# 20 pairs of samples beside the Householder steps in place of 21, with 14 steps for each of the pairs 11 to 19

## The edit

The table GROUPS is changed, and with it what is derived from it. The number of steps stays at 254: 128 beside pairs 0 to 10 as before, and the other 126 as 9 times 14 in place of 7 times 12 and 3 times 14. WITH_STEPS goes from 21 to 20 and FIRST_ROUND from 23 to 22; the loop of pairs with nothing beside them, which ran over pairs 24 to 29, runs over pairs 23 to 29. The total of 32 pairs and the two pairs between the last step and the joins stay.

```diff
         GROUPS = [(0, 1, 11, 0.54), (1, 2, 11, 0.54), (2, 3, 11, 0.54), (3, 4, 11, 0.54), (4, 6, 12, 0.54),
-                  (6, 8, 12, 0.54), (8, 10, 12, 0.54), (10, 11, 12, 0.54), (11, 14, 12, 0.54), (14, 18, 12, 0.54),
-                  (18, 21, 14, 0.54)]
+                  (6, 8, 12, 0.54), (8, 10, 12, 0.54), (10, 11, 12, 0.54), (11, 14, 14, 0.54), (14, 17, 14, 0.54),
+                  (17, 20, 14, 0.54)]
         WITH_STEPS = GROUPS[-1][1]
...
         FIRST_ROUND = WITH_STEPS + 2
```

## The computation

```python
# layer 0: B = 64 samples, N = F = 256; all float32
h = relu(layernorm(x))
w = adj * adj
h = relu(w @ (h @ W1)); h = relu(w @ (h @ W2)); x = x + w @ (h @ W3)      # 256->512->1024->256
# layer 1
h = relu(layernorm(x))
deg = adj.sum(0) + adj.sum(1) - diag(adj)
_, U = eigh(d_inv_sqrt[:, None] * (diag(deg) - adj) * d_inv_sqrt[None, :])   # 256 x 256
agg = einsum('mn,bnd->bmd', U.T, h)
x = x + einsum('nm,bmd->bnd', U, relu(agg @ V1 + b1) @ V2 + b2)
```

## Where the time went without the edit

| | before |
|---|---|
| median of 3 runs | 2367.04 us |
| the profiled execution's own time | 2365.93 us |
| its span in the trace | 2364.1 us |
| TensorE (PE) busy | 2297.2 us, 97% |
| VectorE (DVE) busy | 2011.3 us, 85% |
| ScalarE (ACT) busy | 1104.8 us, 47% |
| GpSimd (POOL) busy | 1103.9 us, 47% |
| chain that ended last | PE 72%, DVE 15%, ACT 4%, issue 4%, POOL 3% |

### Profiler output for the unedited kernel

One profiled execution on the slowest core, in us unless ns is written; L12 is line 12 of the kernel. 1 busy time (PEld: TensorE's weight loads), 2 busy tenths in 40 slices (PEclk: granted clock), 3 DMA queues, 4 the chain that ended last, 5 costly groups with the idle time before them and its releaser, 6 DMA issues.

```text
span 2364.1 us, 44376 instructions
## 1 busy us (share of the span) xinstructions
PE 2297.2 (97%) x11052; PEld 1881.5 (80%) x11052; DVE 2011.3 (85%) x10270; ACT 1104.8 (47%) x2582; POOL 1103.9 (47%) x1780
## 2 busy tenths in 40 slices
PE   5999999999999999999999999999999998999999
PEld 3778777777788777777877778887788887889998
DVE  6999999999999888777788889799999997447776
ACT  3454554545555444544444444444444443244554
POOL 4445454444455555555444465445555444243332
PEclk9999999999999999999999999999999999999999
DMA  2000000000000000000000000000000001014443
GB/s 101 28 28 10 27 19 27 27 28 27 28 27 14 24 27 27 28 18 27 27 28 27 27 27 27 27 10 27 27 27 27 27 27 36 18 50 138 132 133 108
DMA packets 90009, 89.82 MB, mean 38 GB/s; under 512 B 5376, under 2 KB 89088, under 8 KB 89856
## 3 DMA queue, kind: packets, MB, share of 16 engines
q1 hardware_dynamic: 89856, 88.23, 11.7%
HBM read 54.66 MB, written 33.55 MB: 37 GB/s over the span
## 4 chain that ended last, share of the span: by engine, by line
PE 72%; DVE 15%; ACT 4%; issue 4%; POOL 3%; SPq 0%; DMA 0%; POOLq 0%; ACTq 0%; DVEq 0%
PE ps L1462 57%; PE ps L1640 10%; PE ps L1376 2%; DVE A L878 2%; POOL hid2T L522 2%; DVE A L882 2%; DVE xrow_sb L887 1%; ACT squares L616 1%; PE ps L1650 1%; ACT root_s L618 1%; DVE prods L915 1%; ACT hid2T L676 1%; PE ps L1587 1%; DVE sc L896 1%; DVE ps L930 1%
## 5 line engine op out<-in xcount | busy, mean ns | idle before, releaser
L1462 PE MATMUL ps<-w,hid2T 128*128 128x256 f32 x2048 | 473.6, 381 | 20.8 <-ACT hid2T L676 20.5
L1462 PEld LDWEIGHTS ps<-w,hid2T 128*128 128x128 f32 x2048 | 375.0, 190 | 86.4 <-ACT hid2T L676 33.2
L464 POOL COPY Eb<-sc 128x1 f32 (+1 forms) x254 | 47.3, 186 | 528.5 <-DVE v L903 292.8
L1462 PE MATMUL ps<-agg2T,w 128*128 128x256 f32 x1024 | 242.2, 379 | 0.0
L1462 PE MATMUL ps<-hid2T,xin 128*128 128x256 f32 x1024 | 239.0, 380 | 1.6 <-POOL adjT L500 1.6
L1462 PE MATMUL ps<-weightT,hid 128*128 128x256 f32 x1024 | 234.2, 379 | 0.0
L1462 PE MATMUL ps<-w,aggT 128*128 128x512 f32 x512 | 231.2, 592 | 0.0
L1075 DVE RECIPROCAL ps<-ahead 128x40 f32<-128x40 f32 (+1 forms) x768 | 217.9, 329 | 0.1
L1462 PEld LDWEIGHTS ps<-weightT,hid 128*128 128x128 f32 x1024 | 190.1, 191 | 33.1 <-issue 10.7
L1462 PEld LDWEIGHTS ps<-hid2T,xin 128*128 128x128 f32 x1024 | 190.1, 190 | 27.6 <-ACT h2T L669 1.9
L1462 PEld LDWEIGHTS ps<-agg2T,w 128*128 128x128 f32 x1024 | 188.5, 190 | 25.1
(11 more groups left out here) (369 smaller groups left out, 5494.1 us busy)
## 6 DMA issues: line engine op xcount, KB each, us to landing
xl<-in_x_dram SPq DMA_DIRECT2D x64, 256.0 KB, 2.9
xr<-in_x_dram SPq DMA_DIRECT2D x64, 256.0 KB, 2.9
x_dram<-xr SPq DMA_DIRECT2D x64, 256.0 KB, 2.3
xin<-x_dram SPq DMA_DIRECT2D x64, 256.0 KB, 2.8
out_dram<-xin SPq DMA_DIRECT2D x64, 256.0 KB, 2.2
w<-in_L_gnn_W_dram SPq DMA_DIRECT2D x1, 2048.0 KB, 10.1
w<-in_L_gnn_W_dram SPq DMA_DIRECT2D x1, 1024.0 KB, 11.4
w<-in_L_gnn_W_dram SPq DMA_DIRECT2D x1, 512.0 KB, 3.7
```

The lines of the kernel that those rows point to most:

```text
L464: pool.tensor_copy(Eb[:, bass.ds(k, 1)], sc[:, 4:5])
L1462: ins = pe.matmul(dst, a, b, start=start, stop=stop)
```

## Forecast, written ahead of the run

TensorE was taken to bound the kernel almost everywhere, with VectorE's step chain exceeding its budget beside 14 steps. Pairs +23 us and the vanished wait -8 us summed to +15 us, or 2382 us; the prediction was 2381 us, 2366 to 2388.

## On the chip

New time over old: 1.0102, so slower.

The changed kernel takes 2391.38 us (median, 2390.97 to 2391.76) against 2366.86 us: +24.5 us, a ratio of 1.0102 with an interval of 1.009 to 1.0114. It is slower by 1.0%.

What follows compares the result with a forecast made beforehand.

Steps and rivals of the forecast that it cites:

- +23 us for the pairs: Pairs beside the steps: steps end 36 us earlier, while the extra pair with no step beside it costs 59.3 us.
- -8 us for a wait that would go: TensorE ahead of the refinement: its 6.9 us wait goes, perhaps with 1 or 2 us of lower clock behind it.
- Main cause: Pairs 11 to 19: ten pairs' 628 us become 592 us for nine, saving less than the extra free pair's 59.3 us.
- The chain's size: VectorE's chain per step: 4.5 us at 68 columns, 0.004 us more per column, 4.7 us at 120, against 4.44 us budget.
- The 2 us beyond the chain: Pairs with 14 steps: some 2 us added to each, giving about 68.5 us for pair 11 down to 64.5 for 19.
- The way to the other side: Chain hides in wider pairs too: each 14-step pair 63.5 us or less, kernel 2363 us or less; chance of faster 0.12.

## Afterwards

### Why the prediction was right in direction and wrong in size

The forecast was 2381 us (2366 to 2388) and slower: +23 us for the pairs and -8 us for a wait that would go. Measured were 2391.4 us against 2366.9 us.

**Main cause: right.** It said that a pair moves to where it runs alone, and that the pairs it leaves, now with 14 steps each, save less than that pair costs. A pair of samples moved from beside the Householder steps to a place by itself, where it costs 58.9 us, and the nine pairs that hold the 126 steps now took only 34.8 us less than the ten of before, where TensorE's work alone would have saved about 59. The forecast had 59.3 and 36. With 12 steps beside it a pair ran at TensorE's own pace, 62.0 us; with 14 it took 64.6 to 67.5 us. Two things make it so, and both were taken away on the chip. First, the step's chain on VectorE: 4.73 us from one step to the next at 110 columns, against 4.44 us that TensorE needs on average for the work of a slot. With some of VectorE's instructions left out of the chain in both kernels, the difference between them fell from 24.5 to 12.0 us. Second, an order: beside 14 steps ScalarE issues the relu of a block of layer 0 behind the root of the next step, and TensorE waits up to 1.3 us for it in each pair. With those relus moved ahead of the root the changed kernel took 2381.4 us, 10.0 us less, and with the chain shortened in that way as well 2363.4 us. The old kernel has three pairs with 14 steps too, so six of nine such savings count: the chain is 12.5 us of the 24.5, the late relu, by this estimate, some 8 us.

**The chain's size: right in sum, partly by luck.** It was forecast from the old trace at 4.5 us a step at 68 columns and 0.004 us for each column more. In the trace after, the median from product to product within a pair is 4.76 us around 120 columns, 4.59 us around 64 and 4.52 us around 22. So the base was too low, the price of a column was rather 0.002 to 0.003 us, and the two misses nearly offset each other: a chain of 4.7 us was forecast for the widest pair, and 4.76 us measured. The forecast's 66.3 us of chain for that pair is also more than 14 x 4.7 = 65.8 us. Cutting the rows to 20 columns took away 12.6 us (2378.8 us).

**The 2 us beyond the chain, added to each pair: right in size, wrong in its reason.** It was read off the three pairs that already had 14 steps, as 2.4 us beyond TensorE's own 62.1 us, and said to arise where the chain had room. It had too little. The shorter chain alone took such pairs of the old kernel from 64.8 and 64.5 us to 63.9 and 63.8 us, because TensorE's slots are uneven (4.1 and 4.5 us) and the full chain of about 4.5 us overruns the short ones. The late relu is 1.0 to 1.3 us more, and some 0.5 us stays open.

**The step that failed: -8 us for TensorE's wait of 6.9 us ahead of the refinement of the eigenvectors.** The forecast said that VectorE's chain behind the steps would have a pair more of room, so the wait would go. VectorE did get the room: it idles 60.1 us there, where it idled 2.3 us before. But the wait stayed at 6.9 us. VectorE idles for a square root that ScalarE issues behind its copies out of PSUM of the product agg2 of pair 30, and what VectorE does behind that root takes as long as ever, so the wait is pinned to pair 30 and not to the end of the steps. With the root alone issued ahead of that pair's first such copy the changed kernel took 2381.7 us, 9.7 us less: the size of the term was near, and its condition was wrong. With the term at nothing, the rest of the forecast's sum is 2367 + 23 = 2390 us, 1.4 us under the measured time; with it the time left the range by 3.4 us.

**The way to the other side: did not come.** It needed every pair with 14 steps at 63.5 us or less; none was.

Left open are some 4 us of the 24.5: with the shortened chain and the relus moved, a pair with 14 steps takes about 62.9 us, and with the shortened chain one with 12 steps takes 61.9 us. The two more steps are 0.23 us each of TensorE's time, 0.5 us in all, and about 0.5 us a pair is not accounted for; in the one stretch read, TensorE waits that long for an earlier relu. No run changes that wait by itself.

### What to carry to other kernels

Work laid beside a fixed pace is free only while each slot is longer than the chain of the other work; work out that chain, instruction by instruction, before more of it is put in a slot, compare it with the shortest slot and not with the mean, and leave room for the wait of each in-order queue. Before a wait is credited to earlier work, follow the idle time one engine further back: a helper's instruction that is placed at a fixed point of the bound engine's loop holds the wait there, however early its input is ready. When the number of slots changes, look again at what every queue issues ahead of what.

### What was not expected of the hardware

A wait of 6.9 us cost 9.7 us. TensorE ran without a break up to 2013 us and then stood idle for 6.9 us, to 2020 us. Its granted clock was 0.93 and 0.73 in the two stretches of 10 us from 2010 us on, so it was between its two levels of 1.2 and 2.4 GHz on average, and 1.00 from 2030 us on. In the kernel without the wait it was 1.00 in all of these. The clock of 0.73 alone loses (1 - 0.73) x 10 = 2.7 us of work, and 6.9 + 2.7 = 9.6 us. The Trainium skill, TensorE: Matmul & The Clock Gate, What's actually happening, describes the full clock as something that activity releases; these rows agree, with the lower clock only around and behind the idle time.
